# Four Gram blocks in row 0, and batch 1's column norms as two fp32r products

### What is the reference?

```python
K, NUM_BLOCKS, SLOPE = 8, 4, 0.01
# xyz = ctx_4096, points = x, w_center = w_neighbor = fside (block i reads matrix i; only
# two are there, and an index past the end reads the last one)
sq = jnp.sum(xyz * xyz, axis=1)
d2 = sq[:, :, None] + sq[:, None, :] - 2.0 * jnp.einsum('bdn,bdm->bnm', xyz, xyz)
_, idx = jax.lax.top_k(-d2, K)
for i in range(NUM_BLOCKS):
    shortcut = points
    p = leaky_relu(points, SLOPE)
    g = p gathered by idx                       # [b, d, K, n]
    c = jnp.einsum('oi,bin->bon', w_center[i], p)
    gn = jnp.einsum('oi,bikn->bokn', w_neighbor[i], g)
    points = (c + gn.sum(axis=2)) / (K + 1.0) + shortcut
```

### Which lines change?

Row 0 of the Gram matrix now has all its four blocks computed, and rows 1, 2 and 3 two each: the ten blocks and six mirrors stay, but row 0 has no mirror and the other rows have two each. The last tile of the contraction takes the rows in the order 0, 3, 1, 2. VectorE takes row 0 as soon as norms and row 0 are there. In batch 0 the norms' product comes behind row 0, in batch 1 behind rows 0 and 3. For batch 1, ScalarE rounds the summed squares to fp32r (the head), VectorE subtracts the head from them (the tail), and two fp32r products with ones add up in PSUM. ScalarE makes the head after the first activation of batch 0; VectorE makes the tail ahead of its last row of batch 0. In batch 1 ScalarE copies rows 0 and 3 ahead of the norms. In batch 0 it copies row 0 ahead of the norms.

```diff
--- before.py
+++ after.py
@@ -35,10 +35,12 @@
     FIRST, LAST = 0, BLOCKS - 1
 
 
-    OWN = [slice(0, 3), slice(1, 4), slice(2, 4), slice(0, 4, 3)]
-    COPIED = [slice(P, 3 * P), slice(2 * P, 4 * P), slice(3 * P, 4 * P), slice(0, P)]
-
-    ENDING = [3, 0, 1, 2]
+
+    OWN = [slice(0, 4), slice(1, 3), slice(2, 4), slice(1, 4, 2)]
+    COPIED = [slice(P, 4 * P), slice(2 * P, 3 * P), slice(3 * P, 4 * P), slice(P, 2 * P)]
+    MIRRORED = [(), (0, 3), (0, 1), (0, 2)]
+
+    ENDING = [0, 3, 1, 2]
 
     POOL_ROWS = [[], [2, 3]]
 
@@ -78,7 +80,9 @@
         t_rest_sb = sb("t_rest_sb", [P, B, NT, D])
         ident = sb("ident", [P, P])
         ident_bf = sb("ident_bf", [P, P], BF16)
-        ones = sb("ones", [P, P])
+        ones = sb("ones", [P, P], FP32R)
+        sum_head = sb("sum_head", [P, N], FP32R)
+        sum_tail = sb("sum_tail", [P, N], FP32R)
         taken_bf = sb("taken_bf", [P, P], BF16)
         margin = sb("margin", [P, 1])
         zeros = sb("zeros", [P, N], BF16)
@@ -118,6 +122,8 @@
         squares_ready = [sem(f"squares_ready{b}") for b in range(B)]
         pairs_ready = [sem(f"pairs_ready{b}") for b in range(B)]
         square_sums_ready = [sem(f"square_sums_ready{b}") for b in range(B)]
+        sum_head_ready = sem("sum_head_ready")
+        sum_tail_ready = sem("sum_tail_ready")
         norms_done = [sem(f"norms_done{b}") for b in range(B)]
         norms_copied = [sem(f"norms_copied{b}") for b in range(B)]
         ve_rank_ready = [sem(f"ve_rank_ready{b}") for b in range(B)]
@@ -164,7 +170,7 @@
 
         @block.gpsimd
         def _(pool):
-            pool.memset(ones[:, :], 1.0).then_inc(consts_ready, 1)
+            pool.memset(ones[:, :].bitcast(FP32), 1.0).then_inc(consts_ready, 1)
             pool.memset(margin[:, :], -MARGIN).then_inc(consts_ready, 1)
             for m in (ident, ident_bf, taken_bf):
                 pool.memset(m[:, :], 0.0).then_inc(const_step, 1)
@@ -241,8 +247,13 @@
             def rows(b):
 
                 for r in POOL_ROWS[b]:
-                    se.wait_ge(mirror_done[b], r + 1)
+                    se.wait_ge(mirror_done[b], r)
                     se.activation(rank[:, b, r, :], gram[b][r][:, :], ACT.Copy).then_inc(row_copied[b], 1)
+
+            def sum_heads():
+
+                se.wait_ge(square_sums_ready[1], 1)
+                se.activation(sum_head[:, :], squares[:, 1, 0, :], ACT.Copy).then_inc(sum_head_ready, 1)
 
             def half_norms(b):
                 se.wait_ge(norms_done[b], 1)
@@ -302,9 +313,9 @@
             xyz_heads(1, range(CT))
             square(1, 0)
             square(1, 1)
+            own_copy(0, 0)
             half_norms(0)
             own_copy(0, 3)
-            own_copy(0, 0)
             own_copy(0, 1)
             square(1, 2)
             own_copy(0, 2)
@@ -312,10 +323,13 @@
             wt_heads()
             first_act_heads(0)
             first_act(0)
+            sum_heads()
             first_act_heads(1)
             first_act(1)
+            for r in ENDING[:2]:
+                own_copy(1, r)
             half_norms(1)
-            for r in ENDING:
+            for r in ENDING[2:]:
                 own_copy(1, r)
             se.wait_ge(consts_ready, 5)
             turned_copy(0, 0)
@@ -351,11 +365,20 @@
                 ve.tensor_tensor(squares[:, 0, c, :], squares[:, 0, c, :], squares[:, 0, d, :],
                                  ALU.add).then_inc(out_ready, 1)
 
+            def sum_tails():
+
+                ve.wait_ge(sum_head_ready, 1)
+                ve.tensor_tensor(sum_tail[:, :], squares[:, 1, 0, :], sum_head[:, :].bitcast(FP32),
+                                 ALU.subtract).then_inc(sum_tail_ready, 1)
+
             def find_top(b, r):
                 if r in VE_ROWS[b]:
                     if r == 0:
+
                         ve.wait_ge(norms_copied[b], 1)
-                    ve.wait_ge(mirror_done[b], r + 1)
+                        ve.wait_ge(own_copied[b], 1)
+                    else:
+                        ve.wait_ge(mirror_done[b], r)
                     ve.tensor_tensor(rank[:, b, r, :], gram[b][r][:, :], norms[:, b, :],
                                      ALU.subtract).then_inc(ve_rank_ready[b], 1)
                     ve.wait_ge(ve_rank_ready[b], VE_ROWS[b].index(r) + 1)
@@ -417,8 +440,10 @@
             ve.wait_ge(pairs_ready[0], 2)
             add_squares(0, 2, square_sums_ready[0])
             xyz_tails(1, range(CT))
-            for r in range(NT):
+            for r in range(NT - 1):
                 choose(0, r)
+            sum_tails()
+            choose(0, NT - 1)
             choose(1, 0)
             choose(1, 1)
             t_tails(0, FIRST)
@@ -459,16 +484,25 @@
 
             def mirror(b, r):
 
-                pe.wait_ge(own_copied[b], (2, 3, 4, 4)[r])
-                for q in ((3,), (0,), (0, 1), (1, 2))[r]:
+                pe.wait_ge(own_copied[b], max(ENDING.index(q) for q in (r, *MIRRORED[r])) + 1)
+                for q in MIRRORED[r]:
                     tr = pe.transpose(gram[b][r][:, q * P:(q + 1) * P], gram2[:, b, q, r * P:(r + 1) * P],
                                       ident[:, :])
                 tr.then_inc(mirror_done[b], 1)
 
-            def column_norms(b):
-                pe.wait_ge(square_sums_ready[b], 1)
-                pe.matmul(norms_ps[b][:, :], ones[:, :], squares[:, b, 0, :], start=True,
-                          stop=True).then_inc(norms_done[b], 1)
+            def first_column_norms():
+
+                pe.wait_ge(square_sums_ready[0], 1)
+                pe.matmul(norms_ps[0][:, :], ones[:, :].bitcast(FP32), squares[:, 0, 0, :], start=True,
+                          stop=True).then_inc(norms_done[0], 1)
+
+            def second_column_norms():
+
+                pe.wait_ge(sum_head_ready, 1)
+                pe.matmul(norms_ps[1][:, :], ones[:, :], sum_head[:, :], start=True, stop=False)
+                pe.wait_ge(sum_tail_ready, 1)
+                pe.matmul(norms_ps[1][:, :], ones[:, :], sum_tail[:, :], start=False,
+                          stop=True).then_inc(norms_done[1], 1)
 
             def mix_tile(i, r):
                 n = NT + r
@@ -556,24 +590,24 @@
                 gram_part(0, 0, r, 2)
             gram_tiles(0, 1)
             gram_tiles(0, 2)
+            gram_tiles(0, 3, ENDING[:1])
             pe.wait_ge(consts_ready, 5)
-            column_norms(0)
-            gram_tiles(0, 3, ENDING)
-            mirror(0, 0)
+            first_column_norms()
+            gram_tiles(0, 3, ENDING[1:])
             gram_tiles(1, 0, [0])
             mirror(0, 1)
             gram_tiles(1, 0, [1])
             mirror(0, 2)
+            mirror(0, 3)
             gram_tiles(1, 0, [2])
-            mirror(0, 3)
             pe.wait_ge(norms_copied[0], 1)
             gram_tiles(1, 0, [3])
             gram_tiles(1, 1)
             gram_tiles(1, 2)
+            gram_tiles(1, 3, ENDING[:2])
             pe.wait_ge(ve_rank_ready[0], 3)
-            column_norms(1)
-            gram_tiles(1, 3, ENDING)
-            mirror(1, 0)
+            second_column_norms()
+            gram_tiles(1, 3, ENDING[2:])
             pe.wait_ge(wt_tail_ready, 1)
             pe.wait_ge(ve_rank_ready[0], NT)
             pe.wait_ge(norms_copied[1], 1)
```

### What does the profiler show before the change?

The page is one execution under the profiler, slowest core; times in us unless marked ns, Lnnn a source line. Parts: engine busy times, 40 slices in busy tenths (PEclk is TensorE's granted clock), DMA queues, the critical chain, the costliest instruction groups (busy, mean ns, idle before and its releaser), DMA issues.

```text
span 77.3 us, 1120 instructions
## 1 busy us (share of the span) xinstructions
PE 73.7 (95%) x409; PEld 63.2 (82%) x409; DVE 59.8 (77%) x99; ACT 46.7 (60%) x87; POOL 18.4 (24%) x29
## 2 busy tenths in 40 slices
PE   3999999999999999999999999999999999999970
PEld 1389979998899986788988888898888888988970
DVE  1076895999999999777789978779997768999440
ACT  6279999999677997765735064881409295410000
POOL 6200009699999991000000000000000000000000
PEclk9999999999999999999999999999999999999999
DMA  0989995003024540000000000000000000000734
GB/s 1 317 228 386 372 391 206 8 0 67 1 53 83 115 93 0 0 8 0 4 0 0 0 0 0 0 0 0 0 0 0 8 0 0 0 0 0 271 136 136
DMA packets 6213, 5.57 MB, mean 72 GB/s; under 512 B 3520, under 2 KB 4288, under 8 KB 6208
## 3 DMA queue, kind: packets, MB, share of 16 engines
q1 hardware_dynamic: 6208, 5.51, 22.7%
HBM read 3.67 MB, written 1.05 MB: 61 GB/s over the span
## 4 chain that ended last, share of the span: by engine, by line
PE 95%; DVE 1%; issue 0%
PE pair L523 39%; PE pair L448 19%; PE pair L511 14%; PE pair L487 7%; PE pair L516 7%; PE pair L549 4%; PE pair L470 2%; PE pair L464 2%; PE pair L478 1%; DVE feat L407 0%; DVE zeros L410 0%; PE pair L481 0%
## 5 line engine op out<-in xcount | busy, mean ns | idle before, releaser
L523 PE MATMUL pair<-mix,t_tail 128*128 128x512 f32 (+2 forms) x68 | 17.7, 383 | 0.0
L523 PE MATMUL pair<-mix,t_head 128*128 128x512 f32 (+2 forms) x68 | 17.6, 381 | 0.0
L523 PEld LDWEIGHTS pair<-mix,t_tail 128*128 128x128 f32 x68 | 12.3, 188 | 2.4 <-ACT mix L258 0.2
L523 PEld LDWEIGHTS pair<-mix,t_head 128*128 128x128 f32 x68 | 12.3, 188 | 2.2
L292 ACT ACTIVATE act_head<-feat 128x512 fp32r<-128x512 f32 x12 | 7.5, 626 | 9.9 <-DVE feat L396 9.9
L511 PE MATMUL pair<-wt_parts,act_head 128*128 128x512 f32 x48 | 11.9, 391 | 0.0
L401 DVE TENSOR_TENSOR act_tail<-act,act_head 128x512 fp32r<-128x512 f32 x12 | 8.3, 693 | 3.7 <-ACT act L293 3.6
L448 PE MATMUL pair<-xyz_head 128*128 128x384 f32 (+1 forms) x32 | 11.1, 367 | 0.0
L285 ACT ACTIVATE t_head<-pair 128x512 fp32r<-128x512 f32 x12 | 6.5, 596 | 6.1 <-PE pair L516 6.1
L511 PEld LDWEIGHTS pair<-wt_parts,act_head 128*128 128x128 f32 x48 | 8.8, 188 | 1.7
L448 PE MATMUL pair<-xyz_tail,xyz_head 128*128 128x384 f32 (+1 forms) x32 | 9.8, 308 | 0.0
(11 more groups left out here) (51 smaller groups left out, 100.8 us busy)
## 6 DMA issues: line engine op xcount, KB each, us to landing
xyz<-ctx_dram SPq DMA_DIRECT2D x8, 256.0 KB, 4.5
feat<-x_dram SPq DMA_DIRECT2D x2, 512.0 KB, 7.6
out_dram<-feat SPq DMA_DIRECT2D x3, 256.0 KB, 2.1
wt<-wt_dram SPq DMA_DIRECT2D x1, 512.0 KB, 6.5
out_dram<-feat SPq DMA_DIRECT2D x1, 192.0 KB, 1.9
left_t<-left SPq DMA_TRANSPOSE x6, 2.5
out_dram<-feat SPq DMA_DIRECT2D x1, 64.0 KB, 1.6
```

The lines of the kernel that those rows point to most:

```text
L523: mm = pe.matmul(ps[:, cols], part[:, b, m, t * P:(t + 1) * P], mix[:, b, m, cols], start=(start and m == 0), stop=(stop and m == NT - 1))
```

### How long did it take before?

| | |
|---|---|
| time, median of 3 runs | 79.73 us (79.02 to 80.19) |
| the profiled execution: time, span | 79.07 us, 77.3 us |
| TensorE (PE) busy | 73.7 us, 95% of the span |
| TensorE weight loads (PEld) busy | 63.2 us, 82% |
| VectorE (DVE) busy | 59.8 us, 77% |
| ScalarE (ACT) busy | 46.7 us, 60% |
| GpSimd (POOL) busy | 18.4 us, 24% |
| share of TensorE in the chain that ended last | 95% |
| granted TensorE clock, mean | 0.998 of full speed |

### Faster or slower?

Run time went up by 0.65%.

The changed kernel took 79.95 us (median of 20 runs, 79.37 to 80.46) against 79.55 us for the kernel before (20 runs, 78.89 to 80.22). The ratio is 1.0065, 95% interval 1.0043 to 1.0088: it is slower, by 0.4 us by the medians and 0.5 us by the ratio.

What follows compares the result with a forecast made beforehand. TensorE was taken to bound the kernel: its first weight product would start about 0.2 us sooner, a moved transpose taking back some 0.05, so 0.15 us less, 79.6 us; 8 times in 10 between 78.9 and 80.2.

Steps and rivals of the forecast that it cites:

- ScalarE's queue: ScalarE before the first weight product: from 19.39 us, head 0.55, two copies 0.6, norms' copy 0.60, ending near 21.1 us.
- The step that failed: VectorE's tail of the summed squares: about 0.65 us, so batch 1's rows start about 0.1 us later than at 21.67.
- Two fp32r products: Batch 1's norms on TensorE: 0.46 us instead of 0.86 for the float32 norms, so 0.40 us saved.
- VectorE started its first row: Row 0 of batch 0 needs no mirror, so VectorE begins about 0.5 us sooner.
- One transpose moved behind that start: On TensorE, one transpose moves behind the start of the first weight product and takes back some 0.05 us.
- The forecast's own way to the other side: ScalarE's copies and head ahead of the norms end nearer 21.8 us; the weight product starts 0.4 us later: 80.1 us.

### Why was the prediction wrong?

The prediction said that TensorE would save 0.40 us on the norms, that ScalarE's queue would then set the start of the first weight product near 21.1 us, 0.2 us earlier than before, and that the time would fall by 0.15 us to 79.6. The time rose by 0.65% (interval 0.43 to 0.88%), about 0.5 us, to 79.95. Its range, 78.9 to 80.2, held the time; the direction was wrong.

**The main cause.** The tail of batch 1's summed squares (what rounding to fp32r leaves over) is a subtraction on VectorE with both inputs in SBUF, and it begins while GpSimd runs a like subtraction for the activations, also in SBUF. It took 1.42 us instead of 0.69. TensorE's second norms product waits for it, ScalarE's copy of the norms for that product, and the first weight product, with everything behind it, for the copy. With GpSimd held back until the tail was made, and its order kept, the tail took 0.68 us and the weight product came 8.77 us after VectorE's first row instead of 9.22: the collision cost 0.45 us there. With nothing changed but GpSimd's order of work (two small additions moved ahead of its activation tails, so that no long instruction of its met the tail), the tail took 0.68 us as well, the weight product came 8.62 us after that row, and the whole change cost nothing: ratio 0.9999 (0.9969 to 1.0029) instead of 1.0065.

**The step that failed** was VectorE's. The prediction priced the tail at 0.65 us, counted it only against batch 1's rows on VectorE, and said that the products that need VectorE's results leave more room. It never put VectorE's tail into the line that leads to the norms, although the second product waits for it. The room there was small. In the changed kernel TensorE was through with the product of the head at 20.70 us (20.47 + 0.23), and an undisturbed tail would have been made at 20.27 (19.58 + 0.69). The tail was made at 21.00 instead, and the product started at 21.05, 0.35 us late; it then took 0.50 us instead of 0.40. Together that is the 0.45 us. The rest of the 0.60 us between the two executions, 9.22 and 8.62, is where TensorE stood beside VectorE's first row: it was ready for that product 7.48 us after the row in the one and 7.33 in the other, with or without a collision.

**A second term was left out**, the time between ScalarE's copy and TensorE. The prediction let the weight product start when the copy of the norms ends. In all seven profiles with new norms or new Gram rows it started 0.25 or 0.26 us after that end, for instance 22.44 against 22.19 us in the changed kernel and 21.15 against 20.90 with GpSimd's order changed; before the change the copy had ended at 20.34, 0.98 us ahead of the product, and nothing was lost. So this is the new limit also where nothing collides. With GpSimd's order changed TensorE stood idle for 0.18 us ahead of the weight product, which came 0.17 us sooner than before (21.15 against 21.32) and not 0.40.

**What held.** Two fp32r products cost 0.46 us when nothing is waited for (19.63 to 20.10 us in the kernel with GpSimd's order changed) where the float32 product cost 0.86. VectorE started its first row about 0.6 us sooner in an execution with the early start of before (12.53 against 13.14 us). When the tail was undisturbed, ScalarE's queue did set the start of the weight product, at 21.15 us where 21.1 was forecast. That the figures agree so closely is in part luck: in that execution ScalarE's copy ended at 20.90, 0.2 us sooner than in the forecast, and the 0.25 us behind it made up for that. One transpose moved behind that start; it was put at 0.05 us and cost 0.11 (6.47 against 6.36 us from weight product to mixing product).

**The forecast's own way to the other side** was that ScalarE's queue would run to about 21.8 us, for 80.1 us. The time was near that but the cause was not: ScalarE was idle for 0.55 us ahead of the norms' copy.

**The Gram rows alone**, with the norms as one float32 product behind two rows, took 1.0029 of the time before (1.0000 to 1.0057). Putting that product behind two Gram rows delays ScalarE's copy, and the weight product started 0.25 us after the copy's end. The new norms alone, with the old Gram rows, took 1.0042 (1.0014 to 1.0070). The two intervals are wide, so how the 0.5 us divides between the parts is open beyond this.

**What stays open.** That the tail collides, and that the weight product is late by it, is shown in the profiles. That the collision is the whole of the 0.5 us in the timed runs is not. With the tail left out altogether, so that nothing could collide, the kernel still took 1.0109 of the time before (1.0079 to 1.0140), and the same change of GpSimd's order brought it to 0.9989 (0.9955 to 1.0023). That order starts two DMA transposes sooner, and it may help by that as well. The kernel before was not run with it.

**How much of the traces' difference is the change.** The profiled executions differ by 1.2 us in span. TensorE began the second tile 0.82 us later in the changed kernel (7.30 against 6.48 us), in a stretch where the kernels are alike but for the width of the rows, and that delay is not in every profile of a kernel with the new rows. From there to the weight product it took 15.14 us, and 14.84 before; but this count is no measure of the change, since a kernel that gets through the first tile sooner waits more later: the one with the Gram rows alone began its second tile at 6.26 us and needed 15.24 us without any collision. From weight product to mixing product the changed kernel took 0.10 us more (6.46 against 6.36). The medians are the better measure.

**What would have caught it.** The trace of the kernel before already holds such a collision. Timelines of VectorE and GpSimd before the change:

```profile
9.84 2.49 DVE L347 TENSOR_TENSOR xyz_tail<-xyz,xyz_head 128x512 fp32r<-128x512 f32 x4
...
19.50 0.68 DVE L359 TENSOR_TENSOR rank<-pair,norms 128x512 f32<-128x512 f32 x1
```

```profile
11.68 1.81 POOL L177 TENSOR_TENSOR squares<-squares 128x512 f32<-128x512 f32 x1 [9.27 <-ACT squares L233]
...
18.54 2.55 POOL L203 TENSOR_TENSOR act_tail<-act,act_head 128x512 fp32r<-128x512 f32 x2
```

GpSimd's first addition of squares started while the last of VectorE's four subtractions ran, and took 1.81 us; it started 0.65 us before their end (12.33 us). In the profile of the kernel with the Gram rows alone the same addition started 0.09 us before their end and took 1.30 us. The page "SBUF — State Buffer" of the Trainium skill has the rule ("Who interferes with whom"): a VectorE instruction with two SBUF inputs contends with a GpSimd instruction that reads SBUF. Its summary ("Summary: rules for kernel authors") adds that the one that is issued second is blocked until the first has finished. This case's traces agree: the tail ended 1.85 us after GpSimd's start in two kernels in which it was issued 0.43 and 0.94 us after that start. By the same section VectorE's subtraction of norms from a Gram row, with one input in PSUM, does not contend, and the trace agrees: before the change it took 0.68 us at 19.50 us, while GpSimd's activation tails ran from 18.54 to 21.09 us.

### What carries over to other kernels?

Before an operation is given to VectorE, look at what GpSimd runs at that time and where both take their inputs: two SBUF inputs on VectorE against a long GpSimd instruction can cost as long as the rest of that instruction (0.73 us here, with 0.43 us of it gone). When a product is split into parts made by different engines, draw the wait for each part into the path; the part that is ready last sets the start, and a saving on TensorE is worth nothing behind it. Count also the time from the end of one engine's work to the start of the next one's: 0.25 us from ScalarE to TensorE here. If two instructions collide, change the order of the engine that is off the critical path first: here moving two small GpSimd additions ahead of its activation tails gave the whole loss back. Run the old kernel with that order too, to see what the order alone is worth; that is missing here.

### What did the runs show of the hardware that was not expected?

- The block goes both ways. VectorE's tail waited for GpSimd's first activation tail (1.42 us), and GpSimd's second then waited for it: it took 1.74 us instead of 1.30. With GpSimd's two small additions ahead of its activation tails it was GpSimd's small addition that took 0.81 us instead of 0.43, since VectorE had started first.
- A DMA transpose can land late. In the kernel with the tail left out, one of six landed 3.4 us after its issue, where in the other profiles all landed after 2.4 to 2.8 us, and the mixing product waited 0.54 us for what followed from it. With the additions ahead, which issues two of the transposes sooner, the same kernel went from a ratio of 1.0109 to 0.9989. Why that transpose was late was not found, and whether it was late in each timed run of that kernel was not seen.
- ScalarE hands over to TensorE in 0.25 us. In seven profiles the first weight product started 0.25 or 0.26 us after ScalarE's copy of the norms had ended. In four of them the profile calls the last 0.18 us of this "issue" and not a wait for ScalarE; those four alone could not tell it from a pause behind the last Gram product, which started 0.46 us before the weight product in all four. In the two kernels without the tail that distance is 0.86 and 0.48 us, and in the one with the new norms alone a transpose lies between, and the 0.25 us stays.
- TensorE's pace in the first tile differs between executions. In the profile of the changed kernel the first 512-column products with a tail stood 0.43 us apart and later ones 0.23, although the profile's rows show the full granted clock over this stretch; in the profile of the kernel with GpSimd's order changed they stood 0.23 us apart from the start. 512 columns in 0.43 us is the pace of 1.2 GHz, and 0.23 us is near that of 2.4 GHz. Before it, TensorE had in both run the products on zeros and the first head products. Timelines of TensorE, changed kernel and then the other:

```profile
5.52 0.63 PE L473 MATMUL pair<-xyz_tail,xyz_head 128*128 128x512 f32 x1
5.95 0.63 PE L473 MATMUL pair<-xyz_head,xyz_tail 128*128 128x512 f32 x1
...
7.30 0.40 PE L473 MATMUL pair<-xyz_head 128*128 128x512 f32 x1
7.53 0.40 PE L473 MATMUL pair<-xyz_tail,xyz_head 128*128 128x512 f32 x1
```

```profile
5.28 0.39 PE L473 MATMUL pair<-xyz_tail,xyz_head 128*128 128x512 f32 x1
5.51 0.39 PE L473 MATMUL pair<-xyz_head,xyz_tail 128*128 128x512 f32 x1
```

Of the eight profiles three show the slow pace: the changed kernel, the one with GpSimd held, and the one with the tail left out and GpSimd's additions ahead. All three have the wide first row, but so have three of the five that do not show it. Whether the wider first row makes it more frequent stays open.
